# Projections of q, k and v moved within the first FFN, and five score banks in the last attention steps

## What was changed

In blocks 3 to 7 of the first FFN the transposition for the projections comes before the down product, and the projections of q, k and v right behind it, before chunk 1; ScalarE's and VectorE's orders follow, and places 1 to 3 of the early maxima move with them. In steps 1 to 10 of the 11 without maxima, the four scores of a step are issued together and the product with v of the step before follows whole. In steps 1 to 7 of these the scores may also use the two banks of `ps_a[1]`. The output copy of the last but one unit comes one exponential group later, and the warm-up has 18 matmuls in place of 22.

```diff
@@
-WARM_UP = 22
+WARM_UP = 18
@@
-def plan_score(u, s, k):
-
-    i = GH * (STEPS * u + s) + k
-    return i % 3, i - 2
...
+def plan_scores():
+    plan, used = {}, [0] * 5
+    for u in range(2 * GROUPS):
+        for s in range(STEPS):
+            z = tail_step(u >= LAST - 1, u % 2, s)
+            for k in range(GH):
+                banks = range(5) if z is not None and 1 <= z < XT_STEP + LEAD - 1 else range(3)
+                bank = min(banks, key=lambda b: used[b])
+                plan[u, s, k] = bank, used[bank]
+                used[bank] = GH * (STEPS * u + s) + k + 1
+    return plan, used[3:]
@@ scores
-        score_banks = [ps_b[0], ps_b[1], ps_m]
+        score_banks = [ps_b[0][:, :], ps_b[1][:, :], ps_m[:, :], ps_a[1][:, 0, :], ps_a[1][:, 1, :]]
+        scores, lent_free = plan_scores()
@@ ScalarE, block n
                 silu_chunk(n, 0, pairs[gate_pair(n, 0)][0])
                 if n >= 2:
                     copy_xT(2, n - 2)
+                if n >= 3:
+                    split_upper(n - 2)
+                    if n < NBLK - 1:
+                        copy_xT(1, n + 1)
+                    copy_v(n - 2)
                 silu_chunk(n, 1, pairs[gate_pair(n, 1)][0])
-                if n < NBLK - 1:
+                if n < 3:
                     copy_xT(1, n + 1)
                 silu_chunk(n, 2, pairs[gate_pair(n, 2)][0])
                 if n == 2:
                     act.wait_ge(attn_w_loaded, 16 * 5)
-                if n >= 2:
-                    split_upper(n - 2)
-                    copy_v(n - 2)
+                    split_upper(0)
+                    copy_v(0)
@@ ScalarE, unit u
-                        if s == 0 and k == 1 and u > 0:
+                        if u > 0 and (s, k) == ((1, 0) if u == LAST else (0, 1)):
                             copy_o(u - 1)
@@ VectorE, block n
+                if n >= 3:
+                    split_lower(n - 2)
+                    early_max(n, 1)
                 if n >= 1:
                     second_stats(n - 1)
                 gated(n, n % 2, 1, pairs[gate_pair(n, 1)][1])
-                early_max(n, 1)
+                early_max(n, 2)
                 gated(n, n % 2, 2, pairs[gate_pair(n, 2)][1])
-                early_max(n, 2)
+                early_max(n, 3)
...
-                if n >= 2:
-                    split_lower(n - 2)
-                early_max(n, 3)
+                if n == 2:
+                    split_lower(0)
@@ TensorE, block n
                 hidden(n, n, 0, pairs[gate_pair(n, 0)])
                 if n != FIRST_EARLY:
                     early_max(n, 0)
+                if n >= 3:
+                    transpose_xn(2, n - 2)
+                    pe.wait_ge(v_copied, n - 2)
                 if n >= 1:
-                    if n >= 3:
-                        pe.wait_ge(v_copied, n - 2)
                     down(n - 1, n - 1)
                 if n == FIRST_EARLY:
                     early_max(n, 0)
-                if n >= 2:
-                    transpose_xn(2, n - 2)
+                if n == 2:
+                    transpose_xn(2, 0)
                 if n >= 3:
+                    pe.wait_ge(xT_copied, T_INDEX[2, n - 2] + 1)
                     pe.wait_ge(lower_done, 2 * (n - 2))
+                    project_qk(n - 2)
+                    if n < NBLK - 1:
+                        transpose_xn(1, n + 1)
+                    early_max(n, 1)
+                    pe.wait_ge(res_done, n)
+                    project_v(n - 2)
+                    pe.wait_ge(lower_done, 2 * (n - 1))
...
                 hidden(n, n, 1, pairs[gate_pair(n, 1)])
-                early_max(n, 1)
-                if n < NBLK - 1:
+                early_max(n, 2)
+                if n < 3:
                     transpose_xn(1, n + 1)
                 pe.wait_ge(silu_done, CH * n + 1)
                 pe.wait_ge(hid_done, CH * n + 1)
                 hidden(n, n, 2, pairs[gate_pair(n, 2)])
-                early_max(n, 2)
-                if n >= 2:
-                    pe.wait_ge(xT_copied, T_INDEX[2, n - 2] + 1)
+                early_max(n, 3)
+                if n == 2:
...
-                    project_qk(n - 2)
+                    project_qk(0)
                     pe.wait_ge(res_done, n)
-                    project_v(n - 2)
-                early_max(n, 3)
+                    project_v(0)
@@ TensorE, attention
+            def pv_whole(u, s):
+                before = STEPS * u + s - 1
+                for part in range(2):
+                    pv(before // STEPS, before // STEPS // 2, None, before % STEPS, part)
@@ TensorE, step s
                             scores_b(u, c, half, s, k)
-                            if k == 1:
+                            if k == 1 and (z is None or z == 0):
                                 pv_behind(u, g, c, s, 0)
-                        pv_behind(u, g, c, s, 1)
+                        if z is None or z == 0:
+                            pv_behind(u, g, c, s, 1)
+                        else:
+                            pv_whole(u, s)
```

More of the change, by code:

```diff
@@ L97, in step_order @@
     return LONE_ORDER if u == LAST or u == LAST - 1 and s >= STEPS - LEAD else ORDER
-def plan_score(u, s, k):
-    i = GH * (STEPS * u + s) + k
-    return i % 3, i - 2
-def past(count):
-    return not isinstance(count, int) or count > 0
 def tail_step(last, half, s):
@@ L114, in tail_step, with past @@
     return z if last and z >= 0 else None
+def plan_scores():
[9 more added lines that the diff above has]
+    return plan, used[3:]
+def past(count):
+    return not isinstance(count, int) or count > 0
 def macaron(nc, x_in, wqkv_t, qk_b, v_b, wo_t, out_b, wg_t, wu_t, wd_t, out):
@@ L572, in unit @@
                             act.wait_ge(pv_done, g - 1)
-                        act.activation(probs[:, s % 2, h, :], score_banks[plan_score(u, s, k)[0]][:, :], ACT.Exp,
+                        act.activation(probs[:, s % 2, h, :], score_banks[scores[u, s, k][0]], ACT.Exp,
                                        scale=SCALE_QK).then_inc(exp_done, 1)
-                        if s == 0 and k == 1 and u > 0:
+                        if u > 0 and (s, k) == ((1, 0) if u == LAST else (0, 1)):
                             copy_o(u - 1)
@@ L819, in transpose_xn @@
                     pe.wait_ge(xT_copied, i)
+                if stage == 3 and n < 2:
+                    pe.wait_ge(exp_done, lent_free[n])
                 for j in range(BT):
@@ L911, in first_ffn @@
                 hidden(n, n, 2, pairs[gate_pair(n, 2)])
-                early_max(n, 2)
-                if n >= 2:
-                    pe.wait_ge(xT_copied, T_INDEX[2, n - 2] + 1)
+                early_max(n, 3)
+                if n == 2:
+                    pe.wait_ge(xT_copied, T_INDEX[2, 0] + 1)
                     pe.wait_ge(silu_done, CH * n + 2)
                     pe.wait_ge(hid_done, CH * n + 2)
-                    if n == 2:
-                        pe.wait_ge(attn_w_loaded, 16 * 5)
-                    project_qk(n - 2)
+                    pe.wait_ge(attn_w_loaded, 16 * 5)
+                    project_qk(0)
                     pe.wait_ge(res_done, n)
-                    project_v(n - 2)
-                early_max(n, 3)
+                    project_v(0)
             pe.wait_ge(consts_set, 1)
@@ L946, in scores_b @@
             def scores_b(u, c, half, s, k):
-                bank, free = plan_score(u, s, k)
+                bank, free = scores[u, s, k]
                 if free > 0:
                     pe.wait_ge(exp_done, free)
+                elif bank >= 3:
+                    pe.wait_ge(max_done, 2 * STEPS * 2 * GROUPS)
                 j, a = step_order(u, s)[k] // 2, step_order(u, s)[k] % 2
@@ L953, in scores_b @@
                 rows = head_rows(j, ALL_ROWS)
-                pe.matmul(score_banks[bank][:, :], k_stack[rows, c, a, s * P:(s + 1) * P],
+                pe.matmul(score_banks[bank], k_stack[rows, c, a, s * P:(s + 1) * P],
                           q_stack[rows, c, half, a, :],
@@ L979, in pv_behind @@
                 elif part == 0:
-                    for both in range(2):
-                        pv(u - 1, (u - 1) // 2, c, STEPS - 1, both)
+                    pv_whole(u, s)
             def last_qk(n):
```

## The computation

```python
def _L0_attn_ref(x, qkv_w, qkv_b, out_w, out_b):      # 16 heads of 8
    qkv = (jnp.einsum('bne,fe->bnf', x, qkv_w) + qkv_b).reshape(b, n, 3, HEADS, HEAD_DIM)
    q, k, v = (qkv[:, :, 0], qkv[:, :, 1], qkv[:, :, 2])
    scores = jnp.einsum('bnhd,bmhd->bhnm', q, k) / jnp.sqrt(jnp.float32(HEAD_DIM))
    attn = jax.nn.softmax(scores, axis=-1)
    out = jnp.einsum('bhnm,bmhd->bnhd', attn, v).reshape(b, n, EMBED)
    return jnp.einsum('bne,fe->bnf', out, out_w) + out_b

def _L0_ffn_ref(x, w_gate, w_up, w_down):             # hidden 384, weights int / 127
    h = jax.nn.silu(jnp.einsum('bsd,hd->bsh', x, wg)) * jnp.einsum('bsd,hd->bsh', x, wu)
    return jnp.einsum('bsh,dh->bsd', h, wd)

x = x + 0.5 * _L0_ffn_ref(_layernorm(x), w_gate, w_up, w_down)
x = x + _L0_attn_ref(_layernorm(x), qkv_w, qkv_b, out_w, out_b)
x = x + 0.5 * _L0_ffn_ref(_layernorm(x), w_gate, w_up, w_down)
```

## Baseline

| what | value |
|---|---|
| time, median of 3 runs | 831.84 us (831.8 to 832.73) |
| the profiled execution's own time, its span | 838.13 us, 836.3 us |
| TensorE, VectorE, ScalarE busy | 99%, 86%, 75% of the span |
| one row maximum on VectorE (L659) | 1220 ns |
| one exponential on ScalarE (L573) | 597 ns |
| one product `hid` on VectorE (L635) | 690 ns |

### Its profile

How to read it: one execution, slowest core, us unless ns; L and a number is a source line. 1 busy time by engine, 2 the same in 40 slices (tenths; PEclk the granted TensorE clock), 3 DMA queues, 4 the chain that set the end, 5 groups by cost and what they waited for, 6 DMA issues and landing times.

```text
span 836.3 us, 17423 instructions
## 1 busy us (share of the span) xinstructions
PE 824.1 (99%) x7032; PEld 349.5 (42%) x7032; DVE 723.1 (86%) x888; ACT 630.9 (75%) x1156; POOL 103.9 (12%) x198
## 2 busy tenths in 40 slices
PE   8998999999999999999999999999999999999998
PEld 6664653333333333333333333333333333344766
DVE  4775689999999999999999999999999999945453
ACT  2342237999989899999998999998898999976231
POOL 4763240000000110000001100000010000003100
PEclk9997999999999999999999999999999999999999
DMA  5123423202121221202021302021322210011111
GB/s 153 61 62 109 155 102 127 67 19 63 31 51 44 78 62 49 62 20 65 16 80 44 81 15 67 22 60 32 78 59 63 53 29 15 16 30 42 40 38 38
DMA packets 29036, 47.95 MB, mean 57 GB/s; under 512 B 9612, under 2 KB 15756, under 8 KB 26908
## 3 DMA queue, kind: packets, MB, share of 16 engines
q1 hardware_dynamic: 28956, 46.84, 19.9%
HBM read 24.77 MB, written 21.76 MB: 56 GB/s over the span
## 4 chain that ended last, share of the span: by engine, by line
PE 88%; ACT 4%; DMA 3%; DVE 2%; SPq 1%; POOL 1%; issue 1%; DVEq 0%; POOLq 0%
PE ps_a L940 34%; PE ps_o L967 33%; PE ps_o L838 4%; PE ps_a L825 3%; PE ps_a L829 3%; PE ps_b L954 2%; ACT o_sb L560 2%; ACT probs L573 2%; PE ps_b L825 2%; PE ps_b L829 2%; PE ps_m L954 1%; PE ps_b L858 1%; PE ps_m L821 1%; DMA k_stack<-k_halves_scratch 1%; PE ps_a L1030 1%; DMA outputs_scratch<-o_sb 1%
## 5 line engine op out<-in xcount | busy, mean ns | idle before, releaser
L659 DVE TENSOR_REDUCE nmax<-ps_a 128x1 f32<-128x1024 f32 x512 | 612.0, 1220 | 19.1 <-PE ps_a L940 17.5
L573 ACT ACTIVATE probs<-ps_b 128x512 f32<-128x512 f32 x683 | 387.9, 597 | 44.9 <-PE ps_b L954 9.2
L940 PE MATMUL ps_a<-k_stack,q_stack 33*128 33x512 f32 x1024 | 364.8, 442 | 2.5 <-DMA k_stack<-k_halves_scratch 2.2
L967 PE MATMUL ps_o<-probs,v_all 128*9 128x256 f32 x4096 | 311.1, 381 | 0.0
L954 PE MATMUL ps_b<-q_stack,k_stack 35*128 35x512 f32 x683 | 275.9, 446 | 1.5
L940 PEld LDWEIGHTS ps_a<-k_stack,q_stack 33*128 33x128 f32 x1024 | 152.6, 185 | 214.3 <-DVE nmax L659 182.3
L573 ACT ACTIVATE probs<-ps_m 128x512 f32<-128x512 f32 x341 | 203.5, 597 | 21.1 <-PE ps_b L954 2.3
L954 PE MATMUL ps_m<-q_stack,k_stack 35*128 35x512 f32 x341 | 152.2, 446 | 0.7
L967 PEld LDWEIGHTS ps_o<-probs,v_all 128*9 128x9 f32 x4096 | 64.0, 88 | 177.5 <-ACT probs L573 88.6
L954 PEld LDWEIGHTS ps_b<-q_stack,k_stack 35*128 35x128 f32 x683 | 113.6, 184 | 14.9 <-ACT probs L573 11.7
L493 POOL CAST m_halves<-nmax 128x16 fp32r<-128x16 f32 x32 | 6.3, 198 | 528.7 <-DVE nmax L659 528.6
(11 more groups left out here) (69 smaller groups left out, 376.8 us busy)
## 6 DMA issues: line engine op xcount, KB each, us to landing
q_stack<-q_halves_scratch SPq DMA_DIRECT2D x64, 128.0 KB
k_stack<-k_halves_scratch SPq DMA_DIRECT2D x64, 128.0 KB
outputs_scratch<-o_sb SPq DMA_DIRECT2D x32, 256.0 KB, 2.1
k_halves_scratch<-parts SPq DMA_DIRECT2D x9, 512.0 KB, 4.4
q_halves_scratch<-parts SPq DMA_DIRECT2D x14, 256.0 KB, 2.5
gathered<-outputs_scratch SPq DMA_DIRECT2D x8, 256.0 KB, 3.4
gathered<-inverse_sums_scratch SPq DMA_DIRECT2D x8, 256.0 KB, 3.2
out<-x SPq DMA_DIRECT2D x7, 256.0 KB, 2.3
```

Source lines behind the costliest of these rows:

```text
L573: act.activation(probs[:, s % 2, h, :], score_banks[plan_score(u, s, k)[0]][:, :], ACT.Exp, scale=SCALE_QK).then_inc(exp_done, 1)
L659: dve.tensor_reduce(nmax[:, half, j, a, t:t + 1], (bank or ps_a[j])[:, :, :], AX.XY, ALU.max, negate=True).then_inc(max_done, 1)
L940: mm = pe.matmul((bank or ps_a[j])[:, kh, :], q_stack[rows, c, half, a, q0:q0 + P], k_stack[rows, c, a, kh * 512:(kh + 1) * 512], start=Tr ...
L967: mm = pe.matmul(ps_o[VW * h:VW * h + DH + 1, cols], v_all[:, g // BG * KT + s, g % BG * GH + h, :], probs[:, s % 2, h, cols], start=(s == ...
```

## A guess before measuring

TensorE was taken as busy nearly throughout. About 4 us net from the first FFN and 2.7 us from the steps without maxima gave 831.8 - 4 - 2.7 = about 825 us, between 820.5 and 831.

## On the chip

About level: a run takes 0.42% more time than it did.

| | before | after |
|---|---|---|
| median time, 6 runs each | 831.93 us (831.23 to 832.73) | 835.35 us (835.07 to 836.06) |
| ratio, 95% interval | | 1.0042 (1.0029 to 1.0055) |
| the profiled execution's own time, its span | 838.13 us, 836.3 us | 836.06 us, 834.3 us |

A forecast was written before the change was run, and what follows sets the result against it.

The forecast's parts named there:

- the wait and the loss go: 7 us less: First FFN, block 5: the 2.15 us wait for stacked keys and about 5 us of lost clock behind it both vanish.
- The mechanism of the saving: First FFN: block 1's q and k projected about 3.9 us earlier, so the loads land before TensorE asks for them.
- The new waits: First FFN: shared bank pairs make TensorE wait, 1.4 us in blocks 3 and 4 each, 0.4 us in each later, together 3.5 us.
- The last attention steps: Steps without maxima: whole groups and five banks cut ScalarE's 6.2 us idle for scores; 2.7 us less.
- The warm-up: Start of the kernel: four warm-up products fewer may give 0.4 us.
- The rival on the other side: First FFN: small new waits bring the lower clock back, losing the 7 us; about 836 us; chance of slower 0.11.

## Review

### Why the prediction was wrong

The change was forecast 7 us faster, at 825 us. It is 3.4 us slower, at 835.35 us.

**The main cause.** The new order in the first FFN costs more in waits of TensorE than it saves. With that part of the change alone the kernel took 835.63 us beside 832.14 us for the kernel before in 31 executions, 1.0034 (1.0021 to 1.0046) by the ratio on record; with the part for the last attention steps alone 832.07 us, ratio 0.9998 (0.9976 to 1.0019). Within it the largest item is the pair of banks that chunk 2 of a block and chunk 0 of the next share: the projections of q, k and v stood between them before and gave VectorE's product of 0.69 us time to finish. With chunk 2 of blocks 3 and 4 on two banks of its own the FFN part took 833.39 us, 2.24 us of the 3.5 us back. What is left is the split of k that chunk 1 waits for (0.23 us of idle in each of blocks 3 and 4, 0.40 us from start to start) and the smaller waits of blocks 5 to 7 (0.2 to 0.3 us of idle each).

**The step that failed: "the wait and the loss go: 7 us less".** In block 5 of the first FFN TensorE's first row maxima wait for the keys that were stored to DRAM and loaded back as stacks. The forecast took 2.15 us for this wait and 5 us for the half clock behind it, and let both go. They were read correctly from the profiled execution, but that execution wasn't like the timed ones. A note of it stood in the page: its own time was 838.13 us, 6.3 us above the median of 831.84 us, about as much as the clock loss and the longer wait together. A term for the low clock belongs in the sum only if the median has it. Of 31 executions of the kernel before 22 had a mean clock of 1.000 and a median of 831.85 us; nine had 0.996 to 0.998 and 834.12 to 835.85 us. A trace at full clock of a kernel with the same first FFN shows the wait at 0.98 us. So the true saving in the median was, by that one trace, about 1 us. A kernel with the new order in block 3 only, which brings the first keys early, and with chunk 2 of that block on two banks of its own, so that the next chunk 0 needn't wait for VectorE, showed it: 831.25 us beside 832.75 us for the kernel before on that chip (832.02 us at full clock), ratio 0.998 (0.9967 to 0.9994).

**The mechanism of the saving was right.** The last store of block 1's keys is issued 3.7 us earlier after (48.11 against 51.78 us), where 3.9 us was the estimate, and TensorE no longer waits for the loads. The first of these loads is issued 5.1 us earlier (50.05 against 55.19 us), as the stores also landed late in the profiled execution of before; against the trace at full clock with the old order (53.65 us) it is 3.6 us. The low clock was absent in all 6 executions of the changed kernel and in all 30 of the three kernels with the new order in the first FFN, whole or in block 3; of the 64 executions with the old order that ran beside them 16 had it. What the change bought is steadiness: 1.0 us between its fastest and slowest, and none of the kernel before's excursions, at a median that is higher.

**The new waits were foreseen, and taken too small.** The forecast had new waits of TensorE for VectorE of 1.4 us in each of blocks 3 and 4 and 0.4 us in each of three later ones. It put the total at 3.5 us, though the parts add up to 4.0 us. From the start of one block to the start of the next, against the trace at full clock with the old order, blocks 3 and 4 are 1.61 and 1.69 us longer and blocks 6 and 7 0.26 and 0.84 us; block 5 is 0.51 us shorter with a wait of 0.98 us gone, so it pays at least 0.47 us. That makes 4.87 us. With 1 us saved this gives 3.9 us; the part alone measured 3.5 us above the median of before, 3.8 us above the median of its executions at full clock. Had the saving been put at 1 us, the forecast's own terms would have read: 831.8 - 1 + 4.0 - 0.4 - 2.7 = 831.7 us, no change. With what the traces show for each term, the last attention steps below included, the sum is 831.8 - 1 + 4.9 - 0.3 = 835.4 us; the measured time is 835.35 us.

**The last attention steps gave 0.3 us, not 2.7 us.** These are the 11 steps with no maxima left to take; they last 32.24 us before and 31.94 us after. The reason given for a gain, that five banks let four scores stand ready, held in four of the seven steps that have them: a step with an output projection went from 3.24 to 2.73 us, one without from 2.17 to 1.64 us, 2.07 us in the four. In the two steps that follow one without a projection the four scores take 1.0 us instead of 0.66 us, because the weights of the fourth are loaded only when an exponential has ended (0.22 us of waiting each); one of these steps gained 0.18 us and the other lost 0.09 us. Two more things took the gain back. In the last three steps, with three banks, the whole group delays the next scores: they became 0.41, 0.44 and 0.43 us longer, 1.28 us together, where the forecast only let them gain nothing. With those three in halves again the kernel took 830.16 us against 832.07 us for the part with whole groups throughout. And the first product with v of the last unit waits 1.02 us for an output copy that now stands behind five exponentials; that step is 0.58 us longer than before. This second item is read from the trace only; putting the copy elsewhere wasn't tried.

**The warm-up gave nothing that can be seen,** where the forecast had 0.4 us. Four matmuls fewer bring the first transposition from 8.41 to 8.19 us, and by block 2 TensorE waits 1.52 us for GpSimd's normalized rows, where it waited 0.63 us before. That wait was between 0.3 and 1.3 us in the runs with the longer warm-up, so 0.2 us more or less doesn't stand out.

**The rival on the other side** was named at about the right time, 836 us, but that is chance, for its reason was another: that the small waits would bring the low clock back. They didn't; every slice of the page after is at full clock.

### What to carry to other kernels

Hold the profiled execution's own time against the median of the timed ones before a term of the sum is taken from it: where it is several microseconds longer, look for what only that execution has, and leave it out of the forecast of a median. When work is moved forward to feed a transfer, ask also what it had been filling: here it stood between two users of one pair of PSUM banks, and the product it had hidden came to light in each block. Price a new wait by the distance from start to start of its neighbours, not by the idle time alone; and take larger groups only in those steps that also have the banks for them.

### What the runs showed of the hardware

- Granted clock. Waits of 2.15 and 2.25 us at one place were followed by a granted clock of 0.50, which is the 1.2 GHz level, for about 10 us and about 3 us; with a wait of 0.98 us there, and with waits of 1.43 us in block 0 and 1.52 us in block 2 after, it stayed at 1.00, the 2.4 GHz level. The Trainium skill, on the page TensorE: Matmul & The Clock Gate, section What's actually happening, says that a monitor sets the share of clock pulses let through by how busy the array has been of late, and that this monitor's share is only ever half or all; the traces agree, with 0.50 and 1.00, and 0.65 and 0.72 only in windows that hold both. The kernel before has two groups of times: 831.85 and 834.71 us are the medians of its 22 executions at full clock and its 9 others, of the same program.
- Landing of stores. Between the issue of the last store of block 1's keys and the first load that waits for the stores passed, with the old order, 1.9 us in one trace and 3.4 us in two others. TensorE's wait was 0.98 us in the first and 2.15 and 2.25 us in the other two, and the clock fell in these two alone. In the four traces with the new order it was 1.9 us each time.
- Restart of TensorE. A wait shown as 0.23 us of idle moved the next product by 0.40 us, and one of 0.95 us by 1.10 us, with 0.08 to 0.10 us more for the product behind it. A gate product behind a row maximum takes as long, 1.12 us for 1.02 us, with no wait.
- Halves and whole groups. The 16 products of a group in one piece take 0.98 us to the next instruction's start, in two halves about 0.55 us each. The Trainium skill, on the page PSUM — Partial Sum Buffer, section The four PSUM rules, says that one product's output fits in one bank, 512 f32 values; the score tiles of 128 x 512 f32 are that size, so banks are what limits how many stand ready. The trace agrees: with three banks the fourth score of a step waits 0.45 to 0.52 us for an exponential; with five no score shows a wait of its own, and the weight load of the fourth waits 0.22 us in two of the seven steps.
